# Local attention: inverse norms by logarithm and exponential, scaled queries, and another order of the tiles' stages

**Profile.** The page is one execution under the profiler, slowest core; times in us unless marked ns, Lnnn a source line. Parts: engine busy times, 40 slices in busy tenths (PEclk is TensorE's granted clock), DMA queues, the critical chain, the costliest instruction groups (busy, mean ns, idle before and its releaser), DMA issues. The chain is left out here.

```text
span 1662.4 us, 54648 instructions
## 1 busy us (share of the span) xinstructions
PE 1586.0 (95%) x18117; PEld 1094.6 (66%) x18117; DVE 1445.4 (87%) x3252; ACT 1250.6 (75%) x3556; POOL 1168.7 (70%) x1145
## 2 busy tenths in 40 slices
PE   6999999699999999999989989999999999998997
PEld 4666666367767777677756646777677776775664
DVE  4899999899999999999877769999999999996996
ACT  4888888489999999999932239999999999994221
POOL 2798988787777777777732237777777777774664
PEclk9999999999999999999999999999999999999999
DMA  3322221111111111111233311111111111113442
GB/s 115 77 63 63 63 59 51 52 43 45 38 44 35 44 35 44 37 42 44 53 83 95 88 42 36 43 43 39 44 35 44 35 44 36 43 44 83 122 126 83
DMA packets 201098, 93.80 MB, mean 56 GB/s; under 512 B 82578, under 2 KB 192060, under 8 KB 201020
## 3 DMA queue, kind: packets, MB, share of 16 engines
q1 hardware_dynamic: 201020, 92.80, 21.2%
HBM read 50.74 MB, written 25.23 MB: 46 GB/s over the span
## 5 line engine op out<-in xcount | busy, mean ns | idle before, releaser
L914 ACT ACTIVATE pr<-banks,nb,rr 128x128 f32<-128x128 f32 x1024 | 454.0, 457 | 22.3 <-DVE nb L983 18.5
L815 POOL TENSOR_TENSOR rr<-ss,half_neg 128x16 f32<-128x16 f32 x128 | 374.5, 2926 | 19.0 <-POOL ss L812 17.0
L832 POOL TENSOR_TENSOR pr<-pr,rl 128x512 f32<-128x512 f32 x256 | 266.5, 1042 | 99.4 <-DVE rl L945 99.4
L1290 ACT ACTIVATE f_g<-banks,b_s 128x512 f32<-128x512 f32 (+1 forms) x96 | 65.8, 685 | 202.3 <-PE banks L1374 193.1
L953 DVE TENSOR_REDUCE ss<-sq 128x16 f32<-128x1024 f32 x128 | 156.1, 1220 | 70.7 <-ACT sq L863 58.5
L914 ACT ACTIVATION_READ_ACCUMULATOR pr<-banks,nb,rr 128x1 f32 x1024 | 209.2, 204 | 0.0
L961 DVE TENSOR_REDUCE mx<-banks 128x8 f32<-128x1024 f32 x128 | 155.5, 1215 | 6.2 <-PE banks L1096 6.2
L823 POOL TENSOR_TENSOR krot<-ka,rr 128x512 f32<-128x512 f32 x128 | 134.3, 1049 | 22.0 <-POOL rr L815 11.6
L1042 PE MATMUL banks<-ident,pr 128*128 128x128 f32 x1024 | 140.4, 280 | 5.9 <-POOL pr L832 5.9
L1164 PE MATMUL banks<-pT,vt 128*64 128x64 f32 x3072 | 137.4, 224 | 0.0
L1147 PE MATMUL banks<-wo_s,oT 128*128 128x128 f32 x1024 | 136.3, 276 | 0.1
(11 more groups left out here) (125 smaller groups left out, 4111.0 us busy)
## 6 DMA issues: line engine op xcount, KB each, us to landing
ve<-vt SPq DMA_DIRECT2D x128, 128.0 KB, 2.2
hs<-y_d SPq DMA_DIRECT2D x128, 64.0 KB, 2.0
yt<-y_d SPq DMA_DIRECT2D x64, 128.0 KB, 2.1
y_d<-yn SPq DMA_DIRECT2D x64, 128.0 KB, 2.0
f_h<-y_d SPq DMA_DIRECT2D x128, 64.0 KB, 2.0
f_y<-y_d SPq DMA_DIRECT2D x64, 128.0 KB, 2.2
xa<-in_L_attn_x SPq DMA_DIRECT2D x32, 128.0 KB, 2.1
xr<-in_L_attn_x SPq DMA_DIRECT2D x32, 128.0 KB, 2.4
```

Of the source, the lines that this page charges most:

```text
L815: nc.gpsimd.tensor_tensor(rr[:, r, :], ss[:, r, :], half_neg[:], ALU.pow).then_inc(T["rr"], 1)
L832: nc.gpsimd.tensor_tensor(pr[:, e], pr[:, e], rl[:, e].unsqueeze(2).broadcast_to([P, UH, P]), ALU.mult).then_inc(T[("ne", "no")[e]], 1)
L914: a = nc.scalar.activation(pr[:, e, j, :], bank[e][:, j * P:(j + 1) * P], ACT.Exp, bias=nb[:, X.t, UH * e + j:UH * e + j + 1], scale=rr[:, ...
```

**Starting point.**

| | before |
|---|---|
| median of 3 runs (lowest, highest) | 1667.08 us (1666.07, 1667.32) |
| profiled execution: its own time, its span | 1664.15 us, 1662.4 us |
| TensorE busy (modelled ends) | 1586.0 us, 95% |
| DVE busy | 1445.4 us, 87% |
| ScalarE busy | 1250.6 us, 75% |
| GpSimd busy | 1168.7 us, 70% |
| the power on GpSimd (L815) | 374.5 us, 128 times 2926 ns |

**Reference program.**

```python
def l2norm(t):
    return t / jnp.clip(jnp.linalg.norm(t, axis=-1, keepdims=True), 1e-12)

def _layer(x, wqkv, qs, ksc, wo, ...):
    h = shift_token(x)
    q, k, v = jnp.split(h @ wqkv, 3, axis=-1)          # then split into heads
    q = l2norm(q) * qs
    k = l2norm(k) * ksc
    q, k = rotary_xpos(q, k)
    o = local_attention(q, k, v)    # softmax(8 q k^T + mask) v in each window pair
    x = x + o @ wo
    ...                             # gated feed-forward
```

**Modification.**

- The inverse norms of queries and keys are no longer a power on GpSimd. DVE bounds the sums of squares from below (`bounded`), ScalarE takes a logarithm (`logarithm`) and then an exponential with scale -0.5 (`root`). The factor `RAISE` in the logarithm is made up for in the rotary tables.
- GpSimd multiplies the rotated queries by their inverse norms (`norm_q`); the exponentials take no scale per row any more.
- The maximum is written negated by the reduction itself; the separate product `minus_peak` goes.
- The weighing of the values moves one slot later and stands just ahead of the scores on TensorE; the value projection of a tile moves one slot later too. On DVE the sums of squares and the sum of the rotated queries now belong to the newest tile, and the order of the stages changes on ScalarE, DVE and TensorE.

```diff
--- before.py
+++ after.py
@@ -30,6 +30,7 @@
 EPS_LN, EPS_A = 1e-5, 1e-6
 MASKED = -2.0 ** 100
 TINY = 2.0 ** -60
+RAISE = 2.0 ** 20
 LN_EXP, GELU = "natural_log_exp_and_others", "gelu_and_others"
 
 
@@ -46,6 +47,7 @@
     sc = np.concatenate([sc, sc], -1)
     sign = np.concatenate([-np.ones(DH // 2), np.ones(DH // 2)])[None, :]
     tabs = [np.cos(fr) * sc * 8.0, sign * np.sin(fr) * sc * 8.0, np.cos(fr) / sc, sign * np.sin(fr) / sc]
+    tabs = [t * RAISE ** 0.5 for t in tabs]
     out = np.stack(tabs).astype(np.float32)
     return np.ascontiguousarray(out.reshape(4, tokens // P, P, DH).transpose(2, 0, 1, 3).reshape(P, -1))
 
@@ -359,7 +361,6 @@
         kT = sb("kT", [P, 2, 4, TPB, P])
         vt = sb("vt", [P, 2, TPB, HEADS, DH])
         ve = sb("ve", [P, 2, HEADS, DH])
-        mx = sb("mx", [P, 2 * UH])
         nb = sb("nb", [P, TPB, 2 * UH])
         pr = sb("pr", [P, 2, UH, P])
         pT = sb("pT", [P, 2, UH, P])
@@ -370,7 +371,7 @@
 
         T = {k: sem("T_" + k) for k in (
             "h_in0", "h_in1", "y_in0", "y_in1", "ve0", "ve1", "hT_ps", "hT", "q_ps", "k_ps", "v_ps", "qs", "ks", "v",
-            "ss", "ssm", "rr", "qm", "qrot", "km", "ka", "krot", "qT_ps", "qT", "kT_ps", "kT", "s_ps", "mx", "nb",
+            "ss", "ssm", "lg", "rr", "qm", "qrot", "qn", "km", "ka", "krot", "qT_ps", "qT", "kT_ps", "kT", "s_ps", "nb",
             "pe", "po", "le", "lo", "ne", "no", "pe_ps", "po_ps", "pTe", "pTo", "o_ps", "oT", "w_ps", "yn",
             "out0", "out1")}
 
@@ -803,16 +804,14 @@
 
         def t_pool(pool, l, i, p, s):
 
-            def power(X):
-                if not X.live:
-                    return
-                r = 2 * X.p + X.t
-                pool.wait_ge(T["ss"], X.x + 1)
-                apart(pool)
-                nc.gpsimd.tensor_scalar(ss[:, r, :], ss[:, r, :], 1e-24, None, ALU.max).then_inc(T["ssm"], 1)
-                pool.wait_ge(T["ssm"], X.x + 1)
-                until(pool, T["po"], X.x - 3)
-                nc.gpsimd.tensor_tensor(rr[:, r, :], ss[:, r, :], half_neg[:], ALU.pow).then_inc(T["rr"], 1)
+            def norm_q(X):
+                if not X.live:
+                    return
+                pool.wait_ge(T["qrot"], X.x + 1)
+                pool.wait_ge(T["rr"], X.x + 1)
+                q = qrot[:, X.t, :].rearrange("p (h d) -> p h d", d=DH)
+                nc.gpsimd.tensor_tensor(q, q, rr[:, 2 * X.p + X.t, 0:HEADS].unsqueeze(2).broadcast_to([P, HEADS, DH]),
+                                        ALU.mult).then_inc(T["qn"], 1)
 
             def norm_k(X):
                 if not X.live:
@@ -832,7 +831,7 @@
                 nc.gpsimd.tensor_tensor(pr[:, e], pr[:, e], rl[:, e].unsqueeze(2).broadcast_to([P, UH, P]), ALU.mult
                                         ).then_inc(T[("ne", "no")[e]], 1)
 
-            power(Tile(l, i, p, s, 1))
+            norm_q(Tile(l, i, p, s, 1))
             norm_k(Tile(l, i, p, s, 1))
             share(Tile(l, i, p, s, 2), 0)
             share(Tile(l, i, p, s, 2), 1)
@@ -910,11 +909,24 @@
                 act.wait_ge(T["nb"], X.x + 1)
                 until(act, T[("pe_ps", "po_ps")[e]], X.x)
                 for j in range(UH):
-                    h = 2 * j + e
                     a = nc.scalar.activation(pr[:, e, j, :], bank[e][:, j * P:(j + 1) * P], ACT.Exp,
-                                             bias=nb[:, X.t, UH * e + j:UH * e + j + 1],
-                                             scale=rr[:, 2 * X.p + X.t, h:h + 1], accum_out=ls[:, e, j:j + 1])
+                                             bias=nb[:, X.t, UH * e + j:UH * e + j + 1], accum_out=ls[:, e, j:j + 1])
                 a.then_inc(T[("pe", "po")[e]], 1)
+
+            def logarithm(X):
+                if not X.live:
+                    return
+                r = 2 * X.p + X.t
+                act.wait_ge(T["ssm"], X.x + 1)
+                until(act, T["krot"], X.x - 3)
+                nc.scalar.activation(rr[:, r, :], ss[:, r, :], ACT.Ln, scale=RAISE).then_inc(T["lg"], 1)
+
+            def root(X):
+                if not X.live:
+                    return
+                r = 2 * X.p + X.t
+                act.wait_ge(T["lg"], X.x + 1)
+                nc.scalar.activation(rr[:, r, :], rr[:, r, :], ACT.Exp, scale=-0.5).then_inc(T["rr"], 1)
 
             def turned_k(X):
                 if not X.live:
@@ -924,8 +936,11 @@
                 nc.scalar.copy(kT[:, X.p, :, 1 - X.t, :], bank[3][:].rearrange("p (j n) -> p j n", n=P)
                                ).then_inc(T["kT"], 1)
 
+            weighed(Tile(l, i, p, s, 4))
+            values(Tile(l, i, p, s, 2))
             turned_h(Tile(l, i, p, s, 0))
-            weighed(Tile(l, i, p, s, 4))
+            logarithm(Tile(l, i, p, s, 1))
+            root(Tile(l, i, p, s, 1))
             turned_even(Tile(l, i, p, s, 3))
             turned_odd(Tile(l, i, p, s, 3))
             exps(Tile(l, i, p, s, 2), 0)
@@ -933,7 +948,6 @@
             exps(Tile(l, i, p, s, 2), 1)
             turned_k(Tile(l, i, p, s, 1))
             squares_k(Tile(l, i, p, s, 0))
-            values(Tile(l, i, p, s, 1))
 
         def t_dve(dve, l, i, p, s):
 
@@ -949,7 +963,7 @@
                     return
                 dve.wait_ge(T["qs"], X.x + 1)
                 dve.wait_ge(T["ks"], X.x + 1)
-                until(dve, T["rr"], X.x - 3)
+                until(dve, T["lg"], X.x - 3)
                 nc.vector.tensor_reduce(ss[:, 2 * X.p + X.t, :], sq[:].rearrange("p (h d) -> p h d", d=DH), AX.X,
                                         ALU.add).then_inc(T["ss"], 1)
 
@@ -957,9 +971,9 @@
                 if not X.live:
                     return
                 dve.wait_ge(T["s_ps"], X.x + 1)
-                until(dve, T["nb"], X.x)
-                nc.vector.tensor_reduce(mx[:], psA[0].rearrange("p (j k) -> p j k", k=P), AX.X, ALU.max
-                                        ).then_inc(T["mx"], 1)
+                until(dve, T["po"], X.x - 1)
+                nc.vector.tensor_reduce(nb[:, X.t], psA[0].rearrange("p (j k) -> p j k", k=P), AX.X, ALU.max,
+                                        negate=True).then_inc(T["nb"], 1)
 
             def add_k(X):
                 if not X.live:
@@ -975,15 +989,12 @@
                 until(dve, T["qT_ps"], X.x - 1)
                 nc.vector.tensor_tensor(qrot[:, X.t, :], m1q[:], m2q[:], ALU.add).then_inc(T["qrot"], 1)
 
-            def minus_peak(X):
-                if not X.live:
-                    return
-                dve.wait_ge(T["mx"], X.x + 1)
-                until(dve, T["po"], X.x - 1)
-                nc.vector.scalar_tensor_tensor(
-                    out=nb[:, X.t].rearrange("p (e j) -> p e j", e=2), in0=mx[:].rearrange("p (e j) -> p e j", e=2),
-                    scalar=-1.0, in1=rr[:, 2 * X.p + X.t, 0:HEADS].rearrange("p (j e) -> p e j", e=2),
-                    op0=ALU.mult, op1=ALU.mult).then_inc(T["nb"], 1)
+            def bounded(X):
+                if not X.live:
+                    return
+                r = 2 * X.p + X.t
+                dve.wait_ge(T["ss"], X.x + 1)
+                nc.vector.tensor_scalar(ss[:, r, :], ss[:, r, :], 1e-24, None, ALU.max).then_inc(T["ssm"], 1)
 
             def turned_q(X):
                 if not X.live:
@@ -1022,18 +1033,18 @@
                     return
                 straight(nc.vector, k_bank(X), m1k[:], l, 2, X.t).then_inc(T["km"], 1)
 
-            sums(Tile(l, i, p, s, 1))
+            bounded(Tile(l, i, p, s, 1))
             peak(Tile(l, i, p, s, 2))
-            minus_peak(Tile(l, i, p, s, 2))
-            add_q(Tile(l, i, p, s, 1))
             rotate_q(Tile(l, i, p, s, 0))
+            residual(Tile(l, i, p, s, 4))
+            add_q(Tile(l, i, p, s, 0))
             swapped_k(Tile(l, i, p, s, 0))
             inverse(Tile(l, i, p, s, 2), 0)
             straight_k(Tile(l, i, p, s, 0))
-            residual(Tile(l, i, p, s, 4))
             turned_q(Tile(l, i, p, s, 1))
+            inverse(Tile(l, i, p, s, 2), 1)
             add_k(Tile(l, i, p, s, 0))
-            inverse(Tile(l, i, p, s, 2), 1)
+            sums(Tile(l, i, p, s, 0))
 
         def t_pe(pe, l, i, p, s):
 
@@ -1116,7 +1127,7 @@
             def turn_q(X):
                 if not X.live:
                     return
-                pe.wait_ge(T["qrot"], X.x + 1)
+                pe.wait_ge(T["qn"], X.x + 1)
                 until(pe, T["pTe"], X.x - 1)
                 turn(qrot[:, X.t], bank[2], T["qT_ps"])
 
@@ -1174,16 +1185,16 @@
                 turn(krot[:, X.t], bank[3], T["kT_ps"])
 
             turn_h(Tile(l, i, p, s, 0))
+            project_v(Tile(l, i, p, s, 2))
+            weigh(Tile(l, i, p, s, 4))
             scores(Tile(l, i, p, s, 2))
             turn_even(Tile(l, i, p, s, 3))
             turn_odd(Tile(l, i, p, s, 3))
             project_q(Tile(l, i, p, s, 0))
+            out_project(Tile(l, i, p, s, 4))
             project_k(Tile(l, i, p, s, 0))
             turn_q(Tile(l, i, p, s, 1))
```

(3 more changed lines are left out.)

**Estimate beforehand.** The prediction took a five-engine ring through GpSimd's power to bound the 8.11 us slot. With it cut, engines would bind at 7.95 us: 0.16 us x 128 = 20 us saved, giving 1647 us, range 1625 to 1672.

**After the run.** Run time went down by 3.0%.

The changed kernel takes 1616.59 us (median; 1616.08 to 1618.16), the kernel before 1666.95 us beside it: a ratio of 0.970, 95% interval 0.9683 to 0.9717, faster by some 50 us. The forecast of 1647 us (1625 to 1672) had the direction, but less than half of the gain.

A forecast was written before the change was run, and what follows sets the result against it.

The forecast's parts named there:

- The direction: Whole kernel: faster, by 20 us over 128 slots, to 1647 us; chances 0.69 faster, 0.10 the same, 0.21 slower.
- The ring through the power set the slot: Per-tile slot: a ring through five engines, including GpSimd's 2.93 us power and 1.04 us key scaling, sets the 8.11 us.
- The power's removal was needed: GpSimd's power leaves the ring, making it about 1.3 us shorter, near 6.8 us, so it binds no more.
- ScalarE at 7.8 us a slot and a slot of 7.95 us: ScalarE: 7.40 us plus 0.4 for two new activations gives 7.8, with some 0.1 us of gaps; slot expected at 7.95 us.
- The rings at some 7.8 us in the new order: New order: exponentials tied to the next maximum through DVE's add of the keys and sums, estimated at some 7.8 us.
- DVE's adds would stretch beside more GpSimd work: DVE: its adds may take longer while GpSimd does more work beside them; no size given.
- ScalarE's idle 0.42 us would be used up: ScalarE: its wait of 0.42 us a slot for the turned weights should mostly be used up.
- Slower by engines waiting for one another: ScalarE, DVE and TensorE, all within 0.3 us of the slot, wait for one another: slot 8.2 us, 1679 us; slower 0.21.

**Why the direction was right and the size wrong.**

**Main cause.** In the local attention a slot of one tile went from 8.14 to 7.77 us, which over 128 slots is 46.5 of the 50 us. The exponentials lost their scale per row: 457 to 378 ns each, eight in a slot, and with that a ring between ScalarE and DVE (a closed chain of operations, each waiting for the one before it, that comes round once a slot) fell from 8.14 us, the limit, to at most 7.43 us, below TensorE's 7.77 us. A second ring, through the power on GpSimd, stood at 8.06 us: with the scale alone left out of the kernel before, the gain was only 12 us. So the power had to go too. With a scale per row put back into the changed kernel, everything else as changed, it took 1661.85 us with the slot again at 8.14 us: 45 of the 50 us gone. With half of the output projection left out of the changed kernel it took 1574.99 us with a slot of 7.43 us, so TensorE is what limits the changed kernel.

**The direction: right, but in part by luck.** The forecast had the gain come from taking the power away, with the exponentials at their old price. The changed kernel with a scale per row put back is that case, and its 1661.85 us are 0.9976 of the time before, no gain to speak of. The gain also needs the shorter exponentials, for which the forecast allowed nothing.

**The ring through the power set the slot: wrong.** The forecast followed sums, power, key scaling, turn, key copy, squares and sums around, found that they fill 8.11 us, and took that for the limit. At the one place where it met another chain, the key copy, the trace named no releaser: ScalarE had come straight from its exponentials, which ended about as the turn did. Two rings of nearly one length closed there. The one that set the slot runs from the exponentials through the key copy, the key squares, the sums, the maximum and its negation back to the exponentials. The waits of the kernel before show both of its crossings between the engines (450 to 650 us; total, times, longest). In ten slots from 470 to 550 us the sums start 0.19 to 0.20 us behind the end of the key squares, and the exponentials 0.03 to 0.04 us behind the end of the negated maximum, so nothing else holds either back:

```profile
DVE ss L953 <- ACT sq L863: 13.1, 25, 0.6
...
ACT pr L914 <- DVE nb L983: 3.2, 18, 0.2
```

Replacing the power alone by a cheap product, in the kernel before, made the negated maximum collide with the key scaling on GpSimd; it took 0.71 us longer, and the slot 0.70 us (1743.50 us): that operation lay on the limiting ring. Leaving out the scale per row alone, in the kernel before, gave 12 us (1653.65 us), then the key copy began to wait for the power's ring, at 8.06 us a slot.

**The power's removal was needed: right, for a weaker reason.** Its ring was the second, 0.08 us behind the first, and not the one that set the slot. With the power back on GpSimd in the changed kernel, ahead of two scalings instead of one, the slot was 9.12 us and the time 1794.03 us.

**ScalarE at 7.8 us a slot and a slot of 7.95 us: the mis-sized term.** The forecast kept the eight exponentials at their old price and added 0.4 us for logarithm and root. The addition was right: 0.39 to 0.50 us from the start of the logarithm to the start of the copy behind the root. But the old price was wrong, and it made ScalarE the limit of the forecast: ScalarE was measured at 7.09 us a slot, 0.33 us below its 7.42 us of before, since starts of exponentials lie 0.34 to 0.36 us apart instead of 0.44. The change drops the scale, an operand with one value per partition; that was to be seen in the diff. The Trainium skill, "ScalarE: Activation LUTs", section "What ACT_TABLE_LOAD costs", gives about 93 ns for each [128,1] pointer operand of an activation; an estimate from that page is 8 x 93 = 744 ns a slot. The trace agrees: starts lie about 90 ns closer together, 0.72 us for eight. The slot came out at 7.77 us, set by TensorE, whose work the forecast had put aside at 7.99 us because its ends are modelled.

**The rings at some 7.8 us in the new order: too long.** The forecast had estimated a ring from the exponentials to the next maximum, by way of DVE's add of the keys and sums, at 7.8 us. With half of the output projection left out the slot fell to 7.43 us, so no ring through ScalarE and DVE is longer than that.

**DVE's adds would stretch beside more GpSimd work: they did not.** The sum of the rotated keys went from 972 to 660 ns. It starts ahead of GpSimd's share of the weights now, and that product has the wait instead: 1.40 us where it starts 0.17 us behind the sum, and 1.04 us where DVE's operations beside it read PSUM.

**ScalarE's idle 0.42 us would be used up: no.** It only moved, from ahead of the copy of the turned weights to ahead of the copy of the weighed product (10.7 us in 25.7 slots). It costs nothing, since TensorE is full.

**Slower by engines waiting for one another: did not come.** TensorE's own 7.77 us leave 0.36 us to the slot of 8.14 us before, and the changed order let it run without a gap. The forecast also counted DVE among the engines within 0.3 us of the slot; by its own 7.42 us DVE stood 0.7 us off, and it was measured at 7.13 us.

Still open: what the new order, with the weighed product beside the scores, is worth by itself. No run changed the order alone. The changed kernel with the scale per row put back has the slot of before to 0.01 us, so the other edits together moved the steady slot only in company with the shorter exponentials. About 4 us of the gain lie outside the steady slots (50 less 46.5; and the run with the scale put back is 4 us faster at the same slot); they were not followed up.

**What to carry to other kernels.**

Where a ring seems to fill the slot exactly, look at each of its engines for the one that came from its own queue without idle time: there a second ring of the same length may close, and cutting only one gains little (12 of 50 us here). Price an instruction by its form: an operand per partition that falls away from eight instructions (0.72 us a slot here) was worth more than two new small activations cost (0.39 to 0.50 us). And before a GpSimd operation is moved in time, see which DVE operation with two inputs in SBUF it will meet there, however small that one is.

**What the runs showed of the hardware that was not expected.**

With the power replaced by a cheap product in the kernel before, a DVE product of 8 numbers a row took 881 ns instead of 167: a 1.04 us GpSimd product of 512 columns was under way, and the two ended together. The power of 16 columns, 2.92 us long on GpSimd, did nothing of the kind: in the kernel before, the same DVE product and a sum of 512 columns ran beside it, at 505.34 to 508.26 us, in 0.17 and 0.69 us, as these lines of DVE's timeline show.

```profile
505.90 0.17 DVE L983 SCALAR_TENSOR_TENSOR nb<-mx,rr 128x8 f32<-128x8 f32 x1
...
505.98 0.69 DVE L976 TENSOR_TENSOR qrot<-m1q,m2q 128x512 f32<-128x512 f32 x1
```

A long GpSimd instruction is thus not in itself a hindrance to DVE: with the power replaced by a cheap product GpSimd had less to do, and DVE lost more.
